# Residual loads gathered behind the attention, the last two projection weights reordered, and token sums before weight sums

### What does this kernel compute?

```python
q, k, v = x @ Wq, x @ Wk, x @ Wv                 # 16 query heads, 4 key heads of 128
attn = sliding_window_attention(q, k, v, 512)    # softmax in a band of 512 keys
x = layernorm(x + attn @ Wo)
Wg, Wu, Wd = dequant(gate_w), dequant(up_w), dequant(down_w)   # (int32 - 128) * scale
h = silu(x @ Wg.T) * (x @ Wu.T)                  # 2048 -> 8192
x = layernorm(x + h @ Wd.T)                      # 8192 -> 2048
```

### What was edited?

On GpSimd's queue the residuals of blocks 1, 2 and 3 (tiles 2 to 7) are all issued right behind the attention loop; before, those of blocks 2 and 3 were issued behind the weights of their own block. Of the four first slabs, two (`gu(0, 0)`, `gu(0, 1)`) stay behind the weights of block 2, and two (`gu(0, 2)`, `gu(0, 3)`) go behind those of block 3, the fourth block. On VectorE the token sums of all four tiles come before the two weight sums `sum3`. The two half transposes of the last tile change places.

```diff
                 t3_t2(0)
                 t3_t2(1)
+                t3_t2(2)
+                t3_t2(3)
                 sum3(0, 0)
                 sum3(0, 1)
-                t3_t2(2)
-                t3_t2(3)
...
-            for j in range(2, NQT):
-                xr(1, j)
+            for b in range(1, 4):
+                for j in range(2, NQT):
+                    xr(b, j)
...
                 for c in range(4):
                     g.dma_start(wo[b % 2][:, 2048 * c:2048 * c + 2048],
                                 wo_bs[b, :, 2048 * c:2048 * c + 2048]).then_inc(ld_wo[b % 2], 16)
-                for j in range(2, NQT):
-                    xr(b, j)
+                if b == 3:
+                    gu(0, 2)
+                    gu(0, 3)
                 if b == 2:
-                    for x in range(4):
-                        gu(0, x)
+                    gu(0, 0)
+                    gu(0, 1)
...
+            sy.wait_ge(ve_y7, 1)
+            sy.dma_start_transpose(dst[:, 8:16, 384:512], y1b[NQT - 1][:, 1024:2048]).then_inc(ld_tr[NQT - 1], 16)
             sy.wait_ge(ac_y1, NQT)
             sy.dma_start_transpose(dst[:, 0:8, 384:512], y1b[NQT - 1][:, 0:1024]).then_inc(ld_tr[NQT - 1], 16)
-            sy.wait_ge(ve_y7, 1)
-            sy.dma_start_transpose(dst[:, 8:16, 384:512], y1b[NQT - 1][:, 1024:2048]).then_inc(ld_tr[NQT - 1], 16)
```

### What does the profiler show before the change?

How to read it: one execution, slowest core, us unless ns; L and a number is a source line. 1 busy time by engine, 2 the same in 40 slices (tenths; PEclk the granted TensorE clock), 3 DMA queues, 4 the chain that set the end, 5 groups by cost and what they waited for, 6 DMA issues and landing times.

```text
span 1658.2 us, 24445 instructions; the slowest of 8 cores (1650.9 to 1658.2 us)
## 1 busy us (share of the span) xinstructions
PE 1609.3 (97%) x7500; PEld 732.0 (44%) x7580; DVE 978.6 (59%) x1761; ACT 447.6 (27%) x661; POOL 292.4 (18%) x463
## 2 busy tenths in 40 slices
PE   7999999998899999999999999999999999999997
PEld 2444444443344444444444444444444444444443
DVE  1227777654787777777613331777777777344555
ACT  1026666402433233323211011332332332000022
POOL 6014445530101010010000000001010101011143
PEclk9999999999999999999999999999999999999999
DMA  9978798777997544454558766745445445897122
GB/s 141 158 129 122 120 140 141 154 137 145 188 206 146 101 79 92 84 95 84 97 109 177 163 131 139 141 87 92 88 77 102 77 92 98 166 226 130 25 92 112
DMA packets 146446, 202.41 MB, mean 122 GB/s; under 512 B 93456, under 2 KB 95760, under 8 KB 145296
## 3 DMA queue, kind: packets, MB, share of 16 engines
q0 software_dynamic: 41152, 136.33, 47.7%
q1 hardware_dynamic: 103440, 55.86, 15.1%
q10 hardware_dynamic: 1728, 8.65, 1.5%
HBM read 282.59 MB, written 25.17 MB: 186 GB/s over the span
## 4 chain that ended last, share of the span: by engine, by line
PE 87%; DMA 5%; issue 3%; DVE 2%; POOL 1%; SPq 1%; DVEq 0%; ACT 0%; POOLq 0%; ACTq 0%
PE ps L400 46%; PE ps L470 22%; PE ps L497 5%; PE ps L312 3%; PE ps L359 3%; DMA xo<-x_own 2%; PE ps L295 2%; DMA wo<-wo_bs 2%; DMA pT<-prb 1%; PE ps L376 1%; PE ps L259 1%; PE ps L271 1%; PE ps L283 1%; PE ps L274 1%; PE ps L334 1%
## 5 line engine op out<-in xcount | busy, mean ns | idle before, releaser
L470 PE MATMUL ps<-wd,ht 128*128 128x512 bf16 x1630 | 357.4, 379 | 2.7 <-DVE wd L560 0.9
L470 PEld LDWEIGHTS ps<-wd,ht 128*128 128x128 bf16 x1664 | 162.7, 98 | 197.3 <-issue 1.5
L400 PE MATMUL ps<-yT,cmb 128*128 128x512 f16 x1024 | 227.9, 381 | 4.3 <-DVE yT L695 4.3
L400 PE MATMUL ps<-yA,raw 128*128 128x512 f16 x1024 | 226.2, 379 | 0.0
L400 PE MATMUL ps<-yC,cmb 128*128 128x512 f16 x1024 | 226.2, 379 | 0.0
L1150 POOL DMA_DIRECT2D raw<-wg_is x64 | 34.0, 531 | 697.9 <-PE ps L400 598.4
L400 PEld LDWEIGHTS ps<-yT,cmb 128*128 128x128 f16 x1024 | 100.6, 98 | 126.6 <-issue 7.1
L400 PEld LDWEIGHTS ps<-yC,cmb 128*128 128x128 f16 x1024 | 100.2, 98 | 120.8
L400 PEld LDWEIGHTS ps<-yA,raw 128*128 128x128 f16 x1024 | 100.2, 98 | 120.8
L560 DVE TENSOR_SCALAR wd<-wd 128x2048 bf16<-128x2048 bf16 x52 | 35.5, 692 | 171.4 <-DMA wd<-wd_bs 171.4
L1007 ACT ACTIVATE raw<-raw 128x2048 f16<-128x2048 f16 x64 | 121.8, 1904 | 33.8 <-DMA raw<-wg_is 32.3
(11 more groups left out here) (121 smaller groups left out, 1776.6 us busy)
## 6 DMA issues: line engine op xcount, KB each, us to landing
raw<-wg_is POOLq DMA_DIRECT2D x64, 512.0 KB, 5.5
raw<-wu_is POOLq DMA_DIRECT2D x64, 512.0 KB, 7.5
wd<-wd_bs POOLq DMA_DIRECT2D x52, 512.0 KB, 7.0
wq<-wq_os POOLq DMA_DIRECT2D x16, 512.0 KB, 36.9
wo<-wo_bs POOLq DMA_DIRECT2D x16, 512.0 KB, 7.0
Sx<-x_res POOLq DMA_DIRECT2D x32, 256.0 KB, 6.4
ybk<-y1s SPq DMA_DIRECT2D x32, 256.0 KB, 9.7
y1s<-ybk SPq DMA_DIRECT2D x32, 256.0 KB, 5.0
```

Source lines behind the costliest of these rows:

```text
L400: mm = t.matmul(bank((14 * p + x) % 8), w[:, 128 * k:128 * k + 128], y[:, 512 * k:512 * k + 512], start=(k == 0), stop=(k == 7))
L470: mm = t.matmul(bank(j), hcols((4 * s + c) % HALF, 128 * j, 128), wd[w % 4][:, 512 * c:512 * c + 512], start=(n == 0 and c == 0), stop=(n ...
```

### How fast was the old version?

| | |
|---|---|
| median of 3 runs | 1660.8 us (1659.19 to 1751.2) |
| profiled execution, its time | 1659.73 us |
| its span (slowest core, 2) | 1658.2 us |
| spans of the 8 cores | 1650.9 to 1658.2 us |
| TensorE matmuls busy | 1609.3 us (97%) |
| VectorE / ScalarE / GpSimd busy | 59% / 27% / 18% |
| mean granted TensorE clock of core 2 | 0.995 |

### What did the forecast say?

The prediction took TensorE as the bound, its matmuls filling 97% of the span. Terms 5.0 + 2.3 + 0.5 - 1.5 = 6.3 us, taken from about 1660 us, gave 1653.5 us, range 1649 to 1659.

### Faster or slower?

The kernel needs nearly the same time, 0.41% less.

The kernel takes 1652.63 us (median of 6 runs), before 1659.92 us (median of 6): 7.3 us less, ratio 0.9959 with a 95% interval of 0.9948 to 0.997, which is a gain of 5.0 to 8.6 us. All ratios here leave out executions in which a die ran at a lower clock; for each experiment the time of its profiled execution is given, which is an undisturbed one.

What follows compares the result with a forecast made beforehand.

Steps and rivals of the forecast that it cites:

- a wait of 5.0 us that goes: TensorE's 5.03 us wait for the fourth output block's weights, queued on GpSimd's DMA queue, was to vanish.
- a slow block of 2.3 us behind it: The fourth block's 128 matmuls, 29.97 us after the wait's slow restart, were to take 27.6, winning 2.3 us.
- 0.5 us of another wait: TensorE's 4.30 us wait for token sums: swapped half transposes start the pair perhaps 0.5 us earlier; the rest stays.
- 1.5 us for transposes that the moved loads might delay: Attention's last probability transposes, about 4 us slack: competing moved loads might stall TensorE, charged 1.5 us on average.
- 3 MB of residuals, twelve loads: GpSimd's DMA queue: twelve 256 KB residual loads were to leave the stretch behind the third block's weights.
- way to no gain: Moved residuals delay attention's transposes by 12 us, TensorE stalls 8 us and restarts slowly; time about 1662 us.

### Why was the prediction right, and where its terms were off?

The prediction was 1653.5 us (1649 to 1659); the kernel took 1652.63, before 1659.92. It added up a wait of 5.0 us that goes, a slow block of 2.3 us behind it, 0.5 us of another wait, and took off 1.5 us for transposes that the moved loads might delay.

**The main cause.** The weights of the fourth output block came 5.03 us late on the slowest core, because they stood on GpSimd's DMA queue behind the residuals of the third block and four weight slabs. With the residual loads alone moved behind the attention, the weights landed 19.5 us after their issue in place of 26.3, no core waited for them, and the kernel took 1651.99 us, a ratio of 0.9951 (0.9933 to 0.9969). This is the whole gain: with all of the change the ratio was 0.9959 (0.9948 to 0.997).

**Wait and restart, 5.0 + 2.3 us.** Both sizes were right for the slowest core. TensorE had run at half clock for some 4 us behind the wait, and the block had taken 29.97 us; after, it runs through at 27.6. In the mean of the eight cores the wait had been 4.2 us and the restart 1.8, and the mean span fell by as much, 6.0 us. The core that had waited only 1.7 us had gone on without a restart (its block took 27.6 us). The Trainium skill, "TensorE: Matmul & The Clock Gate", section "HAM oscillation — how this bites in real kernels", says that a wait for DMA can put TensorE back to the low clock, so that the next matmuls pay for it; the trace agrees, with 0.50 granted from 396 to 400 us.

**Bytes.** The prediction said that 3 MB of residuals, twelve loads, leave the queue ahead of those weights. That was wrong by half: the block's own six loads had stood behind its weights, so 1.5 MB of residuals left, and two slabs. The prediction never set the time of these bytes against the wait, so it was luck that the conclusion stood all the same: either piece is enough to end the wait. The residuals alone cut 6.8 us from the landing, the two slabs alone 6.9 us (26.3 to 19.4), against a wait of 5.0. Both together cut 12.5 us, of which 7.5 bought nothing. What the loads cost in their new place was left out too: the weights of the third block now landed 12.8 us after their issue in the mean of the cores in place of 10.6, and one core waited 0.5 us for them. With the slabs alone the ratio was 0.9966 (0.995 to 0.9981): the wait for the weights went, but VectorE then waited 3.92 us for a slab, and TensorE's wait for the token sums rose from 4.35 to 5.5 us in the mean of the cores.

**Token sums, 0.5 us forecast.** The prediction read that TensorE's second wait is set by the transposes and not by VectorE's order of work. That was right: the wait ends with the landing of the last half transpose. With token sums ahead of weight sums, VectorE stood 1.64 us waiting for that transpose, issued 4.34 us before. That edit with the swapped halves alone gave 0.9996 (0.9985 to 1.0007). The smallest wait on any core is 3.9 us in the kernels with these edits and 4.2 us in those without, so 0.3 us, too little to see in the time.

**The charge of 1.5 us for the attention's transposes.** The prediction feared that the moved loads would hold up the attention's last probability transposes until TensorE stalls, and its way to no gain rested on the same delay. The delay came, but the stall did not, so the charge was wrong. In the mean of the eight cores the last transposes landed 2.5 us behind the first matmul of the next block's tiles, before 1.5; with the residual loads moved alone it was 1.8. The latest on any core landed 4.3 us behind it, TensorE came to them about 7 us behind it (338.19 - 331.29 = 6.90 us on the slowest core), and it waited on no core. The moved loads go by the software queue, the transposes by another (hardware, in the profile's list of queues). The Trainium skill, "DMA: Bandwidth & Descriptors", section "Queues, rings and completion order", says that each DMA engine serves the queues that have work in turn, packet by packet. By that the loads share the engines with the transposes and do not stand in front of them; a delay of about 1 us agrees. It is no proof: the twelve loads were issued behind the transposes, and no run has them in front.

**The sum.** Predicted 5.0 + 2.3 + 0.5 - 1.5 = 6.3 us; measured 7.3, with an interval of 5.0 to 8.6, so the time alone cannot tell a sum with the charge from one without it. The gain reached the end because TensorE was dense behind it, and because the three slowest cores before (1656.8 to 1658.2 us) had all waited 4.7 to 5.1 us: the slowest of the eight spans fell by 6.5 us (1658.2 to 1651.7).

### What carries over to other kernels?

When an engine waits for a load, look at what stands in front of that load on its queue, and compare the time of that with the wait: here either of two pieces of 6.9 us would have ended a wait of 5, and the second was worth nothing. Move first what can go into a stretch where the DMA engines have room (here their share was 0.00 to 0.31 at the end of the attention), rather than to a place behind, where something else may wait for it, as VectorE did for the late slab; then look what stands behind it in its new place. Reordering work on an engine whose last input is a DMA gains only until that DMA lands; price the restart of TensorE together with a wait of several microseconds (here 1.5 to 3.0 us on seven of the eight cores).

### What was not expected of the hardware?

A similar idle time of TensorE did not always lower its clock. Before, core 6 waited 2.65 us for the weights of the fourth output block, and its granted clock fell (0.59, the third number from the end, in the 3.8 us behind the wait):

```profile
390.20:394.00 3.80, 3.80 (x11) 1.45 (x12) 1.94 (x5) 0.00 (x0) 0.00 (x0) 0.59 0.37 146
```

With only the order of the token sums and half transposes changed, core 4 waited 2.8 us at the same place and went on at full clock (1.00):

```profile
389.30:394.00 4.70, 4.70 (x22) 2.13 (x23) 2.65 (x6) 0.00 (x0) 0.00 (x0) 1.00 0.49 183
```

So the restart is not a fixed price of a wait. The same shows at the wait for the token sums: it hardly changed (4.35 to 4.1 us in the mean of the cores), but the 32 matmuls behind it took, start to start, 8.6 us on seven of eight cores before and 9.0 to 9.6 us on six of eight after. On the slowest cores the granted clock was still 1.00 in the 4.3 us of that wait before (core 2), and had begun to fall in the 4.8 us of it after (core 7, 0.74 in the mean). So 0.5 us of the gain, in the mean of the cores, was given back there; what sets the moment of the fall was not settled.
